# A decoder's last feed-forward taken sequence by sequence, with attention's weighing and its zero fills moved

**Trace summary.** How to read it: one execution, slowest core, us unless ns; L and a number is a source line. 1 busy time by engine, 2 the same in 40 slices (tenths; PEclk the granted TensorE clock), 3 DMA queues, 4 the chain that set the end, 5 groups by cost and what they waited for, 6 DMA issues and landing times.

```text
span 1091.2 us, 24009 instructions
## 1 busy us (share of the span) xinstructions
PE 873.4 (80%) x8434; PEld 658.0 (60%) x8434; DVE 460.0 (42%) x1280; ACT 524.8 (48%) x1003; POOL 284.5 (26%) x339
## 2 busy tenths in 40 slices
PE   2489999684199899889988999935888888887893
PEld 1256666343199898889888989922444444444452
DVE  4235555265132323132313132305666666663475
ACT  2034434241176666566656666712444444454552
POOL 2101311123403242324232324341422222311123
PEclk9999999895599999999999999977999999999995
DMA  5735220076113222222222223254444544400001
GB/s 129 183 105 108 67 54 3 10 241 208 58 50 93 68 89 74 78 71 86 73 79 73 79 73 95 65 130 93 102 81 94 108 109 109 98 3 2 1 11 30
DMA packets 112821, 89.50 MB, mean 82 GB/s; under 512 B 13232, under 2 KB 103216, under 8 KB 112688
## 3 DMA queue, kind: packets, MB, share of 16 engines
q1 hardware_dynamic: 106560, 78.06, 27.9%
q0 software_dynamic: 4416, 9.45, 2.9%
q10 hardware_dynamic: 1728, 0.39, 0.2%
HBM read 56.55 MB, written 29.88 MB: 79 GB/s over the span
## 4 chain that ended last, share of the span: by engine, by line
PE 42%; DMA 13%; DVE 11%; POOL 10%; ACT 9%; issue 8%; ACTq 4%; SPq 3%; POOLq 0%; DVEq 0%
PE bank L1379 7%; PE bank L1369 7%; POOL slots_x L1188 4%; PE bank L491 4%; POOL scratch_b L1196 4%; ACT scratch_e L583 4%; DVE nmax L653 3%; ACTq L612 3%; DMA big<-mt_sb 3%; PE bank L467 3%; PE bank L536 3%; DMA rest<-slots_x 2%; PE bank L1511 2%; SPq L346 2%; PE bank L477 2%
## 5 line engine op out<-in xcount | busy, mean ns | idle before, releaser
L1369 PE MATMUL bank<-qkp 128*128 128x128 f32 x1472 | 200.5, 280 | 5.1 <-ACT qkp L1395 3.3
L1379 PE MATMUL bank<-big,qkp 128*128 x1472 | 198.5, 278 | 6.7 <-ACT qkp L1401 5.9
L1369 PEld LDWEIGHTS bank<-qkp 128*128 128x128 f32 x1472 | 183.3, 196 | 8.9 <-ACT qkp L1395 5.6
L1379 PEld LDWEIGHTS bank<-big,qkp 128*128 128x128 f32 x1472 | 181.4, 194 | 9.5 <-issue 9.5
L653 DVE TENSOR_REDUCE nmax<-bank 128x8 f32<-128x1024 f32 x96 | 117.5, 1224 | 151.9 <-PE bank L477 151.7
L583 ACT ACTIVATE scratch_e<-bank,score_scale 128x1024 f32<-128x1024 f32 x96 | 107.0, 1115 | 154.2 <-PE bank L502 145.3
L1418 DVE COPY qkp<-bank 128x128 f32<-128x128 f32 x184 | 53.4, 291 | 250.7 <-PE bank L1360 216.6
L1395 ACT COPY qkp<-big 128x512 f32 x184 | 113.7, 618 | 86.6 <-issue 55.6
L1401 ACT ACTIVATE qkp<-bank 128x512 f32<-128x512 f32 x184 | 109.0, 592 | 46.5 <-PE bank L1369 38.3
L638 POOL TENSOR_TENSOR lnv<-lnv,neg_half 128x4 f32<-128x4 f32 (+1 forms) x22 | 24.3, 1103 | 361.6 <-DVE lnv L631 361.6
L1188 POOL DMA_INDIRECT slots_x<-scratch_b,small x64 | 61.9, 967 | 173.9 <-DVE small L1321 156.7
(11 more groups left out here) (235 smaller groups left out, 1204.9 us busy)
## 6 DMA issues: line engine op xcount, KB each, us to landing
rest<-slots_x SPq DMA_DIRECT2D x40, 256.0 KB
big<-parts_q SPq DMA_DIRECT2D x72, 128.0 KB, 5.1
big<-parts_k SPq DMA_DIRECT2D x72, 128.0 KB, 4.7
slots_y<-scratch_b SPq DMA_DIRECT2D x20, 256.0 KB
slots_y<-chunks SPq DMA_DIRECT2D x20, 256.0 KB
parts_q<-qkp SPq DMA_DIRECT2D x12, 384.0 KB, 2.5
parts_k<-qkp SPq DMA_DIRECT2D x12, 384.0 KB, 2.6
big<-zero_rows SPq DMA_DIRECT2D x32, 128.0 KB, 4.9
```

What stands on the lines that cost most here:

```text
L1369: mm = pe.matmul(pb(2 + j % 2)[:, P * c:P * c + P], w1_block[j % 2][:, P * c:P * c + P], xsT_sb[j % 2], start=True, stop=True, skip_group_ ...
L1379: mm = pe.matmul(pb(6 + j % 2)[:, 0:D], hT_sb[j % 2][:, P * c:P * c + P], w2_sb[:, bass.ds(e + P * c, D)], start=(c == 0), stop=(c == FC - 1))
```

**Starting point.**

| | us |
|---|---|
| median of 3 runs (lowest, highest) | 1095.74 (1095.73, 1099.95) |
| the profiled execution's own time | 1092.97 |
| span of its profile | 1091.2 |
| PE busy, share of the span | 873.4 (80%) |
| PEld | 658.0 (60%) |
| ACT | 524.8 (48%) |
| DVE | 460.0 (42%) |
| POOL | 284.5 (26%) |
| mean granted clock of TensorE, of full speed | 0.941 |

**Reference program.**

```python
x = _layernorm(x + _L0_attn_ref(x, ...))            # 16 heads of 8, relative bias
x = _layernorm(x + _L0_xattn_ref(x, ctx_1024, ...))
x = _layernorm(x + _L0_ffn_ref(x, ...))             # 16 experts, 4 rounds
x = _layernorm(x + _L1_attn_ref(x, ...))            # causal
x = _layernorm(x + _L1_xattn_ref(ctx_1024, x, ctx_1024, mask, ...))
x = _layernorm(x + _L1_ffn_ref(x, ...))

def _L1_ffn_ref(x, w1, conv_w, conv_b, w2):         # w1 512x128, w2 128x512
    h = bit_linear(x, w1)            # per token: round(x*127/max|x|) by ternary weights
    h = depthwise_conv1d(h.transpose(0, 2, 1), conv_w, conv_b)   # 3 taps over the tokens
    h = _silu(h.transpose(0, 2, 1))
    return bit_linear(h, w2)
```

**Change tried.** In the attentions the weighing on TensorE moves from before the second score half to behind the first turned half; the turns and projections of older sequences move before the second score half; ScalarE's order follows. The zero fills of the stacked tiles, the first two times in a stage, are issued ahead of the wait for the chunk's parts. In the last stage the up-projection has the tokens of one sequence as its weights and all 512 hidden features as its columns, so that its result has tokens on partitions and the first turn goes. The convolution's bias, now along the columns, is split into three bfloat16 rows and added by a product with ones. The stage's order is one sequence per step.

```diff
...
+            def clear_maximum(p):
+                for r in range(FIRST_MAX, TERMS):
+                    sp.dma_start(stack[r:P:TERMS, p, 0, :, :], zero_rows(TERMS * 2)).then_inc(stacked[p], 16)
             def restack(n):
                 p = n % 2
-                if n >= 2:
-                    sp.wait_ge(stacked[p], 16 * PIECES * (n // 2))
-                for w in range(2):
-                    sp.wait_ge(parts_made[p], 2 * (n // 2) + w + 1)
-                    sp.dma_start(parts_dram[p][w].ap().rearrange("n d t -> d n t"), qkp[:, p, w, :, :]).then_inc(
-                        parts_stored[p][w], 16)
                 if n == 0:
...
                         sp.dma_start(stack[r0:r0 + 2, p, 1, :, :], ones_dram.ap()[0:64, :]).then_inc(ones_placed[p], 16)
+                    clear_maximum(p)
                 if n >= 2:
+                    sp.wait_ge(stacked[p], 16 * PIECES * (n // 2))
+                for w in range(2):
+                    sp.wait_ge(parts_made[p], 2 * (n // 2) + w + 1)
+                    sp.dma_start(parts_dram[p][w].ap().rearrange("n d t -> d n t"), qkp[:, p, w, :, :]).then_inc(
+                        parts_stored[p][w], 16)
+                if n >= 2:
                     sp.wait_ge(st_ready, 2 * CB * (n - 1))
-                for r in range(FIRST_MAX, TERMS):
-                    sp.dma_start(stack[r:P:TERMS, p, 0, :, :], zero_rows(TERMS * 2)).then_inc(stacked[p], 16)
+                if n not in (0, 1, NCH, NCH + 1):
+                    clear_maximum(p)
                 for w, terms in ((0, Q_TERMS), (1, K_TERMS)):
...
                     scores(t, 0)
-                build_at(last, t, 0, lambda *b: build_pe(pe, *b))
                 if g0 <= t - 4 < g1:
...
                     pe.transpose(pb(7)[:, 0:P], onorm[:, :], ident[:, :]).then_inc(oh_ready, 1)
+                build_at(last, t, 0, lambda *b: build_pe(pe, *b))
+                if g0 <= t - 3 < g1:
+                    g = t - 3
+                    pe.wait_ge(o_copied, g + 1)
+                    if g:
+                        pe.wait_ge(on_ready, g)
+                    for q in range(QUADS):
+                        mm = pe.transpose(pb(5)[:, P * q:P * q + P], osb[g % 2][:, P * q:P * q + P], ident[:, :])
+                    mm.then_inc(ot_ready, 1)
+                if g0 <= t - 4 < g1:
+                    g = t - 4
+                    pe.wait_ge(oh_made, g + 1)
+                    pe.matmul(pb(7)[:, 0:D], oh[:, :], weights_of(g // NSEQ)[3], start=True, stop=True).then_inc(
+                        proj_ready, 1)
+                if t < g1:
+                    scores(t, 1)
+                if g0 <= t - 1 < g1:
+                    if t - 1 in (0, CB, NSEQ, NSEQ + CB):
+                        pe.wait_ge(ones_placed[(t - 1) // CB % 2], 16 * 2 * (1 + (t - 1) // NSEQ))
+                    pe.wait_ge(m_placed, 32 * t)
+                    scores_t(t - 1, 0)
                 if g0 <= t - 2 < g1:
...
                     mm.then_inc(av_done, 1)
-                if t < g1:
-                    scores(t, 1)
-                if g0 <= t - 1 < g1:
-                    if t - 1 in (0, CB, NSEQ, NSEQ + CB):
-                        pe.wait_ge(ones_placed[(t - 1) // CB % 2], 16 * 2 * (1 + (t - 1) // NSEQ))
-                    pe.wait_ge(m_placed, 32 * t)
-                    scores_t(t - 1, 0)
-                if g0 <= t - 4 < g1:
-                    g = t - 4
-                    pe.wait_ge(oh_made, g + 1)
-                    pe.matmul(pb(7)[:, 0:D], oh[:, :], weights_of(g // NSEQ)[3], start=True, stop=True).then_inc(
-                        proj_ready, 1)
-                if g0 <= t - 3 < g1:
-                    g = t - 3
-                    pe.wait_ge(o_copied, g + 1)
-                    if g:
-                        pe.wait_ge(on_ready, g)
-                    for q in range(QUADS):
-                        mm = pe.transpose(pb(5)[:, P * q:P * q + P], osb[g % 2][:, P * q:P * q + P], ident[:, :])
-                    mm.then_inc(ot_ready, 1)
                 build_at(last, t, 1, lambda *b: build_pe(pe, *b))
...
             for t in range(g0, g1 + 4):
-                build_at(last, t, 0, lambda *b: build_act(act, *b))
                 if g0 <= t - 4 < g1:
                     g = t - 4
                     act.wait_ge(oh_ready, g + 1)
                     if g:
                         act.wait_ge(proj_ready, g)
                     act.copy(oh[:, :], pb(7)[:, 0:P]).then_inc(oh_made, 1)
+                build_at(last, t, 0, lambda *b: build_act(act, *b))
+                if g0 <= t - 1 < g1:
+                    exp_of(t - 1, 0)
                 if g0 <= t - 2 < g1:
                     g = t - 2
                     act.wait_ge(av_done, g + 1)
                     if g >= 2:
                         act.wait_ge(ot_ready, g - 1)
                     act.copy(osb[g % 2][:, :], pb(4)).then_inc(o_copied, 1)
-                if g0 <= t - 1 < g1:
-                    exp_of(t - 1, 0)
                 build_at(last, t, 1, lambda *b: build_act(act, *b))
...
+            step(pool.memset(conv_b[:, :], 0.0))
+            step(pool.memset(conv_rows[:, :], 0.0))
             pool.memset(abias[:, :], 0.0).then_inc(const_made, 1)
...
                     dve.tensor_scalar(t, f, -1.0, None, ALU.max).then_inc(f1_made, 1)
+            if step == TERNARY_STEP + 5:
+                rest_b = p_t[:, 0:FF]
+                link(dve.tensor_copy(conv_rows[0:96, :], conv_b[0:96, :]))
+                link(dve.tensor_tensor(rest_b[0:96, :], conv_b[0:96, :], conv_rows[0:96, :], ALU.subtract))
+                link(dve.tensor_copy(conv_rows[32:64, :], rest_b[32:64, :]))
+                link(dve.tensor_copy(conv_rows[64:96, :], rest_b[64:96, :]))
+                link(dve.tensor_tensor(rest_b[64:96, :], rest_b[64:96, :], conv_rows[64:96, :], ALU.subtract))
+                link(dve.tensor_copy(conv_rows[64:96, :], rest_b[64:96, :]))
             if step in TAP_STEPS:
...
         magic_t = scratch_b[:, 5700:5701]
-        hs = [big[:, 8192 + 2048 * n:10240 + 2048 * n].rearrange("p (c t) -> p c t", c=FC) for n in range(2)]
+        hs = [big[:, 8192 + 512 * n:8704 + 512 * n] for n in range(2)]
         hq_b = [scratch_e[:, 2560 + 256 * n:2816 + 256 * n].bitcast(BF16) for n in range(2)]
         hqT_b = [scratch_e[:, 3072 + 256 * n:3328 + 256 * n].bitcast(BF16) for n in range(2)]
-        FFN_FIRST = -CB - 1
-        FFN_PE_ACT, FFN_DVE = NSEQ + 1, NSEQ + 2
-        FFN_BESIDE = {2 * NSEQ + 1 + i: FFN_FIRST + i for i in range(2)}
+        FFN_FIRST = -1
+        FFN_PE_ACT, FFN_DVE = NSEQ + 2, NSEQ + 3
+        FFN_BESIDE = {2 * NSEQ + 1 + i: FFN_FIRST + i for i in range(3)}
         CLEAR_AT, SCALE_AT, ROUND_AT = 2 * NSEQ - 6, 2 * NSEQ - 4, 2 * NSEQ - 2
...
         def ffn_pe(pe, steps):
-            def turn(k):
-                n, j = k // CB, k % CB
-                b = 4 + j % 2
-                if j == 0:
-                    pe.wait_ge(b_free[2], fb(2, n, 1) + 1)
-                    pe.wait_ge(b_free[3], fb(3, n, 1) + 1)
-                pe.wait_ge(b_free[b], fb(b, n, j // 2))
-                for c in range(FC):
-                    mm = pe.transpose(pb(b)[:, P * c:P * c + P], hs[n % 2][:, c, P * j:P * j + P], ident[:, :])
-                mm.then_inc(b_ready[b], 1)
             def turn_rounded(k):
...
                 mm.then_inc(b_ready[0], 1)
+            def up(k):
+                n, j = k // CB, k % CB
+                b = 2 + j % 2
                 pe.wait_ge(b_free[0], fb(0, n) + 1)
-            def up(n, c):
-                b = 2 + c % 2
-                pe.wait_ge(b_free[b], fb(b, n, c // 2))
-                for j in range(3):
-                    mm = pe.matmul(four(pb(b)), w1taps[:, j, P * c:P * c + P], xpad[n % 2][:, :, j:j + P],
-                                   start=(j == 0), stop=(j == 2))
+                pe.wait_ge(b_free[b], fb(b, n, j // 2))
+                pe.matmul(pb(b), ones_b[:, :], conv_rows[:, :], start=True, stop=False)
+                for tap in range(3):
+                    mm = pe.matmul(pb(b), xpad[n % 2][:, j, tap:tap + P], w1taps[:, tap, :], start=False,
+                                   stop=(tap == 2))
                 mm.then_inc(b_ready[b], 1)
             for k in steps:
-                n, c = (k + CB + 1) // CB, (k + CB + 1) % CB
+                n, j = (k + 1) // CB, (k + 1) % CB
                 if k == FFN_FIRST:
                     pe.wait_ge(s_free, 2 * 3 * NSEQ)
                     pe.wait_ge(exp_done, 2 * 3 * NSEQ)
-                if k == -1:
+                if k == 2:
                     pe.wait_ge(build_free, nbuild(3 * NCH - 1, "v") + 1)
-                    pe.wait_ge(o_copied, 3 * NSEQ)
-                    pe.wait_ge(on_ready, 3 * NSEQ)
                     pe.wait_ge(z_made, 3 * NSEQ)
-                if 0 <= k - 1 < NSEQ:
-                    turn_rounded(k - 1)
-                if n < NCH and c == 0:
-                    up_first(n)
-                if n < NCH:
```

(94 more changed lines are left out.)

**After the run.** Change in run time: -1.4%.

The changed kernel takes 1081.29 us (median of 4 runs, 1079.04 to 1083.19) where the kernel before takes 1097.36 us (median of 4 runs, 1095.73 to 1099.95: the three of the table above and one more): a ratio of 0.9857, interval 0.9825 to 0.9889, or 15.7 us less. The profiled execution took 1079.04 us, its span is 1077.2 us. The forecast was 1060 us, and its range began at 1042 and ended at 1078: faster, but by less than half of what was forecast.

The account below looks back on a forecast made before the run. A ring through four engines, not TensorE alone, was taken to pace the last two attentions. Gains of 12 (attentions), 11.5 (zero fills) and 12 (last stage), about 35 us, gave 1060 us, range 1042 to 1078.

Parts of the forecast that it names:

- a shorter period of the attentions' sequences: Last two attentions: taking the weighing out of the waits shortens each of some 30 sequences by 0.4 us, 12 us together.
- zero fills off the path: Starts of both attentions and the second's next chunk: fills run during building, 5 us each, 15 less 3.5, so 11.5.
- 12 from the last stage: Last stage: turns removed, next chunk turned early and less left at the end, 12 us net.
- the drain: After the last up-projection, 27 us before: only one sequence instead of four left to reduce, 11 us less.
- turns that go less a product with ones: Last stage: sixteen turns of 0.45 us go, a ones product of about 0.27 comes; 3 us gained.
- turning the next chunk early: Last stage: the next chunk is turned ahead of time, 2 us gained.
- ScalarE's quantising bursts: Last stage: ScalarE's bursts of quantising should give 4 us back.
- new work: Added costs: 1.5 us for two memsets ahead of the first loads, 2 us for splitting the bias on VectorE.
- a 4.9 us piece of the chain: Second attention, fill of 4.92 us at 757.24 us: lies on the path, taken as 5 us of gain.
- a ring of waits through four engines: Last two attentions: exponential, weighing, second score half, maximum, transpose, copy, DMA issues set the pace; 7.07 us falls to about 6.7.
- 0.4 us for each of some 30 sequences: Last two attentions: 1.08 us of weighing leaves each turn, 0.70 of projection and copy enters; 12 us in all.
- The way to the other side: Maxima's DMAs stall 48 sequences by 0.8 us each and the last stage waits each round: 1104 us; slower 0.03.

**Why the prediction was right in the last stage, and wrong by a factor of two.**

The prediction forecast 35 us less in three parts (12 from a shorter period of the attentions' sequences, 11.5 from zero fills off the path, 12 from the last stage) and 1060 us; 15.7 us less were measured (ratio 0.9857, 1081.29 us). The measured gain is the last stage's 11 us and the fills' some 6; the attentions' new order gave nothing that the runs show. So the main error is the 12 us of the attentions: the 24 sequences in their middle took 184.8 us before and 184.4 after.

**The last stage: right, 12 us forecast, 11 measured.** With the last stage alone put back the ratio to the kernel before was 0.9960 instead of 0.9857, 11.3 us. That is net of the work that the new stage needs earlier, two memsets and the splitting of the bias, which the forecast had taken off elsewhere (3.5 us). In the traces the drain from the end of the last up-projection to the end of the kernel fell from 27.1 to 15.7 us, where 11 us less were forecast: only one sequence, and not four, is still to be reduced behind the last product. The rest of the stage came out even: from its first product to the end of the last up-projection 65.6 us before and 66.1 after. The forecast had 1 us there (3 for turns that go less a product with ones, 2 for turning the next chunk early, less 4 for ScalarE's quantising bursts); the three were not measured apart. The product with ones took 0.38 us where 0.27 had been taken.

**The zero fills: right in direction, over-sized.** The forecast was 5 us at each of three places, since the fills were to run while the parts are being built, less 3.5 for new work. When only the fills and the stores behind them were put back, 5.9 us of the 15 were lost (ratio 0.9911 instead of 0.9857, intervals that overlap a little; the traces give 3.2 us at the first start and 3 to 4 at the second). Two steps failed.

- The fills did not leave the path at the two starts of an attention. SP issues its DMAs in order, and it waits for the fill to land before the rows of ones and the stores of the parts. At the start of the second attention the chain now goes through a fill of 5.30 us and a store of 5.21 us (the median of all such stores is 2.5 to 2.7): the queries' parts were made at 719.89 us and stored from 724.58 on. Counted from the end of the stage ahead, the stacks were issued only 1.0 us earlier and the first products came 3.0 us earlier; the difference is that the last stack landed after 3.21 us instead of 5.10. The stores also stand 0.58 us apart there, where it was 2.7 us before; whether the fills or the other store made them slow, no run shows.
- For the second chunk the stacks were issued 10.6 us earlier (753.39 us instead of 764.00), and the four sequences ahead of it took 30.0 us instead of 29.8. The forecast read a 4.9 us piece of the chain as 5 us of gain; TensorE had waited for these stacks for 1.1 us only, and other waits were right behind.

At the first start the first maximum came 3.2 us earlier, with two memsets that put the first load at 2.14 us instead of 0.97; 5 - 1.5 had been forecast. There too the fill stayed in the chain, 5.75 us long. Behind the first attention's last sequence, where VectorE now splits the bias, 2.2 us were lost: its last maximum was 3.3 us earlier, the normalising behind it 1.0. The last two normalisings stand 4.40 us apart with the split, and 2.60 in the kernel with the last stage put back, which has none; so 1.8 of the forecast's 2 us are seen there.

**The attentions' order: wrong, 12 us forecast, nothing measured.** The forecast read a ring of waits through four engines in the trace, one turn for each sequence, and took the weighing out of it. The failing step is "0.4 us for each of some 30 sequences". The new length of the ring was right: in the last sequences, behind which no queries, keys or values are built for a later chunk, the turn went from 7.07 to 6.66 us, forecast 6.7. (By the chain the weighing is still in it; it ends together with VectorE's work on the maxima, at 954.08 us.) But the 7.07 had been read from those sequences, and only the last three of 31 periods are like them. In every other chunk of four, three sequences build, and their mean periods are 7.24, 8.39 and 8.21 us before and 7.33, 8.36 and 7.97 after; the fourth, which builds nothing itself, has 6.96 before and 7.08 after. The 24 sequences in the middle took 184.8 us before, 184.4 after, 184.1 with the order alone put back, and 184.8 with the projection moved out of the ring as well. In that last kernel the last sequences even fell to 6.34 us: each order emptied one wait of TensorE and filled another, for exponentials, for the copy ahead of the projection, or for VectorE. In 200 us TensorE waited 29.4 us before and 31.1 after.

One of the waits that held whatever the order was then taken away. In a sequence that builds keys, VectorE's two small operations that split the maxima took 0.71 and 1.19 us where 0.17 is their length elsewhere, each ending with an operation of GpSimd, which was splitting the keys and adding a bias. With GpSimd held back until they were done, that sequence's period fell from 8.65 to 7.10 us and the 24 sequences to 179.5 us, although the fourth of each chunk then took 8.98 us, waiting for the next chunk's stacks. The Trainium skill, "SBUF — State Buffer", section "Who interferes with whom", states that a VectorE operation in a 2-port mode, which a cast can enter, contends with GpSimd for a shared port pair, and that whichever comes second is blocked for the other's whole instruction; and that a VectorE instruction with two SBUF inputs contends with a GpSimd instruction that reads SBUF. The ends of these operations, 0.03 and 0.04 us behind GpSimd's, agree with it; in which mode the cast ran no run here shows. For the sequences that build queries or values, and for the fourth, which wait binds was not shown one by one. What is left of the waits, the maxima's DMAs (10.2 us in 200, 5.2 once GpSimd was held back) and the stacks of the next chunk (6.8 us in 200 once GpSimd was held back), was not tried.

**What the order cost, and the forecast did not see.** By the traces the new order lost 3.2 us over the last three periods: 4.0 in the last of them, with 0.8 won in the two ahead. ScalarE's burst for the last stage's first chunk now stood ahead of the copy that the projection, and with it the second score half, waits for; TensorE waited 3.52 us for that copy and did 1.35 us of work in 4, its granted clock went from 2.4 GHz (1.00) to 0.60 and 0.54 of it in two stretches of 4 us, close to its lower level of 1.2 GHz, and the sequence took 11.37 us where it had taken 7.38. With that copy alone put ahead of the burst it took 7.04 us at full clock. The whole kernel's ratio did not move with it (0.9856), so this loss is shown in the trace and not in the times.

**The way to the other side** was that the maxima's DMAs, nearer to their reader, stall each of 48 sequences by 0.8 us. TensorE's wait for them did grow, from 6.7 to 10.2 us in 200, but that is 0.13 us for each sequence and not 0.8.

**What to carry to other kernels.**

Read a ring's length from the sequences that make up most of the stage, and over the whole cycle of the schedule (here four sequences, three of which build), not from the clean ones at its end: a period won there is worth only as many turns as are like it. Before pricing a wait that leaves the path, look at how long the engine behind it really waits there, and at what else ends within a microsecond of it; the chain gives the length of a piece, not the gain of taking it away. Before moving a transfer ahead, look at what its queue issues behind it: here the stores came to wait for the fills. Where a stage drains through slow small steps, look at how much is left behind its last product: here one sequence instead of four took 11 of 27 us away.

**What the runs showed of the hardware.**

- A cast and a subtraction of 128x16 elements on VectorE, 0.17 us each when alone, took 0.71 and 1.19 us while GpSimd ran operations of 1.16 and 1.26 us, and ended within 0.04 us of them. With GpSimd's work some 1.7 us later they took 0.17 and 0.18 us.
- Stores of the parts (384 KB) took 4.9 to 5.5 us when both were issued right behind zero fills and some 0.6 us apart, against a median of 2.5 to 2.7 us.
- A stretch of 4 us in which TensorE had 1.35 us of work, at a mean granted clock of 0.60, was followed by 4 us at 0.54, in which the weighing took 1.70 us instead of 1.05.
